# Order of the opening, loads of the weights and the last norm in a sparse-attention and expert layer

### What does this kernel compute?

```python
q, k, v = (x @ W.T + b for W, b in ((Wq, bq), (Wk, bk), (Wv, bv)))      # 16 heads of 8
scores = x @ Wks + bks                                                  # one per key
idx = top_k(where(causal, scores, -inf), 64); idx = minimum(idx, pos)   # per query
att = softmax(q . k[idx] / sqrt(8)) . v[idx]
x1 = layernorm(x + att @ Wo.T + bo)
p = softmax(x1 @ gate_w.T); top, sel = top_k(p, 2)
routed = sum over the two e of: (silu(top*x1 @ w1[e]) * (top*x1 @ w3[e])) @ w2[e]
shared = (silu(x1 @ w1s) * (x1 @ w3s)) @ w2s
y = layernorm(x1 + shared + routed)                                     # no scale or offset
```

### Which lines change?

- The zeroing of the bias rows comes first on VectorE, and their load before that of wq on ScalarE's queue. The inputs in token order (xn) and bo are loaded ahead of the queries' spread. Some memsets change place or engine.
- In turns 0 and 1 the candidates of the next round, and their projection, come ahead of the later query blocks (queries(s, 1), split_q(s, 1)).
- The weights w1, w3 and w2 come in nine pieces, one a turn from turn 4; each piece of w1 and w3 has a semaphore, and is split from turn 6 (before: 7) on.
- The first norm's shift is computed on GpSimd from a mean negated on VectorE; in the experts' loop GpSimd takes the product of step 1 before unit 1's deviation.
- Unit 1's turn, logits and gates come a step sooner; unit 0's second norm is applied on ScalarE.
- Unit 1's down-projection goes to two banks, and its second norm runs by halves of two tiles.

```diff
 sync:
             for s in range(SEQS):
                 sp.dma_start(xt_sb[:, s, tokens(1)], x_t[s][:, tokens(1)]).then_inc(xt_in[s][1], 16)
-            sp.wait_ge(qbd_zeroed, ZEROING)
+            for s in range(SEQS):
+                sp.dma_start(xn_sb[:, s], x[s].rearrange("(t p) c -> p t c", p=P)).then_inc(xn_in, 16)
+            sp.dma_start(bo_sb[:], bo.to_broadcast([P, C])).then_inc(bo_in, 16)
+            sp.wait_ge(bf_zeroed, 1)
...
+                sp.wait_ge(hl_zeroed, s + 1)
...
-            for dst, src in [(gate_w[:], gate_t), (w_in[:, 0], w1), (w_in[:, 1], w3), (w2_sb[:], w2)]:
-                sp.dma_start(dst, src).then_inc(weights_in, 16)
+            sp.dma_start(gate_w[:], gate_t).then_inc(gate_w_in, 16)
+            for n, (w, of) in enumerate(W_PIECES):
+                sp.wait_ge(a_done, HALVES * (LOAD_AT + n))
+                sp.dma_start(w_in[:, w, of], (w1, w3)[w][:, of]).then_inc(weights_in[n], 16)
+            for n, (_, of) in enumerate(W_PIECES[0:NE // W_PIECE]):
+                sp.wait_ge(a_done, HALVES * (LOAD_AT + len(W_PIECES) + n))
+                sp.dma_start(w2_sb[:, of], w2[:, of]).then_inc(w2_in, 16)
...
 gpsimd:
+            def shift_of(u, sets, negated, ready, done):
+                pool.wait_ge(negated, u + 1)
+                pool.wait_ge(ready, u + 1)
+                pool.tensor_tensor(shift[:, sets], minus_mean[:, sets], rstd[:, sets], ALU.mult).then_inc(done, 1)
...
-            pool.memset(qbd_hl[:, 1, FIRST:NBLK - 4].bitcast(F32), 0.0).then_inc(qbd_zeroed, 1)
+            pool.memset(vals[:], 0.0).then_inc(vals_zeroed, 1)
...
                 if i == 0:
                     begin(0)
-                    begin(1)
-                    pool.memset(vals[:], 0.0).then_inc(vals_zeroed, 1)
                     pool.wait_ge(vals_zeroed, 1)
                     spread_values(0, 1)
+                    begin(1)
                 if i == 1:
                     spread_values(1, 1)
+                    pool.memset(qbd_hl[:, 1, FIRST:NBLK].bitcast(F32), 0.0).then_inc(hl_zeroed, 1)
...
             for n in range(N_UP):
+                if n == NE + 4:
+                    inverse_deviation(0, 1, mv2_ready, 1, var2_done, rstd2_ready)
+                    shift_of(0, 1, negated2, rstd2_ready, shift2_ready)
+                if not is_shared(n):
+                    product(n)
                 if n == 1:
                     inverse_deviation(1, 0, mv_ready, UT, var_done, rstd_ready)
-                if n == NE + 4:
-                    inverse_deviation(0, 1, mv2_ready, 1, var2_done, rstd2_ready)
-                if not is_shared(n):
-                    product(n)
-            inverse_deviation(1, 1, mv2_ready, 1, var2_done, rstd2_ready)
+                    shift_of(1, 0, negated, rstd_ready, shift_ready)
+            for half in range(HALVES):
+                tiles = slice(2 * half, 2 * half + 2)
+                pool.wait_ge(last_mv_ready, half + 1)
+                pool.tensor_tensor(var[:, 1, tiles], mv[:, 1, tiles, 1], eps[:, tiles], ALU.add).then_inc(last_var_done, 1)
+                pool.wait_ge(last_var_done, half + 1)
+                pool.tensor_tensor(rstd[:, 1, tiles], var[:, 1, tiles], minus_half[:, tiles], ALU.pow).then_inc(last_rstd_ready, 1)
 tensor:
                 if i == 0:
                     turn(1, 1)
-                    queries(0, 1)
...
                 if i < TURNS and k + 2 <= NCAND:
                     project(s, k + 2)
-                if i == 1:
-                    queries(1, 1)
+                if i < SEQS:
+                    queries(i, 1)
...
+                if n == 2:
+                    turn_x1(1)
                 if n == 3:
-                    turn_x1(1)
-                if n == 4:
                     gate_logits(1)
                 down(n)
-                if n == 6:
+                if n == 5:
                     turn_gates(1)
 scalar:
-            act.dma_start(wq_in_sb[:], wq_t).then_inc(wq_in, 16)
             act.wait_ge(rows_zeroed, 1)
             act.dma_start(bias_rows[0:1, 0:KVS], b_kvs).then_inc(bias_in, 16)
             act.dma_start(bias_rows[0:1, KVS:KVS + C], bq.rearrange("c o -> o c")).then_inc(bias_in, 16)
+            act.dma_start(wq_in_sb[:], wq_t).then_inc(wq_in, 16)
...
-                    act.wait_ge(weights_in, 16 * N_WEIGHTS)
+                    act.wait_ge(weights_in[i - W_HI_AT], 16)
...
+                if n == NE + 5:
+                    norm2(0)
 vector:
             for i in range(TURNS + 2):
                 if i == 0:
+                    split_keys(0, 1)
                     candidates(1, 1)
+                    split_q(0, 0)
                     spread_bf(1)
...
                 if i == 0:
                     split_q(1, 0)
                     split_keys(1, 1)
-                    split_q(0, 1)
-                if i == 1:
-                    dve.memset(ones_head[:], 0.0).then_inc(ones_zeroed, 1)
-                    dve.wait_ge(ones_zeroed, 1)
-                    for j in range(GRP):
-                        dve.memset(ones_head[:, j, HS * j:HS * (j + 1)], 1.0).then_inc(ones_head_set, 1)
-                    split_q(1, 1)
                 if i < TURNS and k + 2 <= NCAND:
                     candidates(s, k + 2)
+                if i < SEQS:
+                    split_q(i, 1)
...
-            norm2_moments(1)
-            norm2(1)
+            for half in range(HALVES):
+                last_moments(half)
+            for half in range(HALVES):
+                last_norm(half)
```

More of the change, by code:

```diff
@@ L184, in post_ln_layer @@
         rstd = sb("rstd", [P, 2, UT])
-        shift = sb("shift", [P, UT])
+        minus_mean = sb("minus_mean", [P, 2, UT])
+        shift = sb("shift", [P, 2, UT])
         eps = sb("eps", [P, UT])
@@ L229, in post_ln_layer @@
         spread_bf_in, spread_hl_in = [sem("spread_bf_in0"), sem("spread_bf_in1")], [sem("spread_hl_in0"), sem("spread_hl_in1")]
-        first_in, later_in, weights_in = sem("first_in"), sem("later_in"), sem("weights_in")
+        first_in, later_in = sem("first_in"), sem("later_in")
+        weights_in = [sem(f"weights_in{n}") for n in range(6)]
+        gate_w_in, w2_in = sem("gate_w_in"), sem("w2_in")
         xt_in = [[sem(f"xt_in{s}_{part}") for part in range(2)] for s in range(SEQS)]
@@ L248, in post_ln_layer @@
         bq_rows_ready, bq_done, bq_ready = sem("bq_rows_ready"), sem("bq_done"), sem("bq_ready")
-        qbd_zeroed, wkvs_ready = sem("qbd_zeroed"), sem("wkvs_ready")
+        bf_zeroed, hl_zeroed, wkvs_ready = sem("bf_zeroed"), sem("hl_zeroed"), sem("wkvs_ready")
         bias_ready, bias_new_zeroed, bias_new_ready = sem("bias_ready"), sem("bias_new_zeroed"), sem("bias_new_ready")
@@ L264, in post_ln_layer @@
         gate_step, lsub_ready, gate_ready = sem("gate_step"), sem("lsub_ready"), sem("gate_ready")
+        half_done, last_z_ready, last_stats_done = sem("half_done"), sem("last_z_ready"), sem("last_stats_done")
+        last_mv_ready, last_var_done, last_rstd_ready = sem("last_mv_ready"), sem("last_var_done"), sem("last_rstd_ready")
+        last_y_ready = sem("last_y_ready")
+        negated, negated2, shift2_ready = sem("negated"), sem("negated2"), sem("shift2_ready")
         shared_ready, gated_g_ready, gated_u_ready = sem("shared_ready"), sem("gated_g_ready"), sem("gated_u_ready")
@@ L274, in post_ln_layer @@
         var2_done, rstd2_ready, routed_ready = sem("var2_done"), sem("rstd2_ready"), sem("routed_ready")
-        N_WEIGHTS = 4
         GROUP = P // GRP
@@ L282, in post_ln_layer @@
         SPREAD = 16 * SLOTS
-        ZEROING = 3
         IDLE = 5
@@ L290, in post_ln_layer @@
         W_PIECES = [(w, slice(e, e + W_PIECE)) for w in range(2) for e in range(0, NE, W_PIECE)]
-        W_HI_AT, W_LO_AT = 7, 8
+        LOAD_AT, W_HI_AT, W_LO_AT = 4, 6, 7
         def wait(eng, s, count):
@@ L347, in turned_bank, with down_bank @@
             return bank_kv[0] if u == 0 else bank_m
+        def down_bank(u, t):
+            if u == 0:
+                return bank_kv[0][:, t * C:(t + 1) * C]
+            return (bank_kv[1], bank_o)[t // 2][:, (t % 2) * C:(t % 2 + 1) * C]
         def logit_bank(u):
@@ L395, in _ @@
                                  ).then_inc(spread_hl_in[s], 16)
-                sp.dma_start(xn_sb[:, s], x[s].rearrange("(t p) c -> p t c", p=P)).then_inc(xn_in, 16)
-            sp.dma_start(bo_sb[:], bo.to_broadcast([P, C])).then_inc(bo_in, 16)
             sp.dma_start(wo_sb[:], wo_t).then_inc(wo_in, 16)
-            for dst, src in [(gate_w[:], gate_t), (w_in[:, 0], w1), (w_in[:, 1], w3), (w2_sb[:], w2)]:
-                sp.dma_start(dst, src).then_inc(weights_in, 16)
+            sp.dma_start(gate_w[:], gate_t).then_inc(gate_w_in, 16)
[5 more added lines that the diff above has]
+                sp.dma_start(w2_sb[:, of], w2[:, of]).then_inc(w2_in, 16)
             for u in range(UNITS):
@@ L412, in _ @@
             half = TILES // UNITS
[L413 to L418, removed]
+            sp.wait_ge(y_ready, 1)
```

(92 more changed lines are left out.)

### What does the profiler show before the change?

The page is one execution under the profiler, slowest core; times in us unless marked ns, Lnnn a source line. Parts: engine busy times, 40 slices in busy tenths (PEclk is TensorE's granted clock), DMA queues, the critical chain, the costliest instruction groups (busy, mean ns, idle before and its releaser), DMA issues. The chain is left out here.

```text
span 148.3 us, 4877 instructions; the slowest of 8 cores (141.2 to 148.3 us)
## 1 busy us (share of the span) xinstructions
PE 125.5 (85%) x2031; PEld 94.6 (64%) x2031; DVE 99.6 (67%) x260; ACT 58.2 (39%) x129; POOL 57.2 (39%) x76
## 2 busy tenths in 40 slices
PE   6499649999839999999989979968999698999800
PEld 1574417667427776767777757758888586888700
DVE  6656554488613799779893993697099618999252
ACT  2234352345502356654492634335439403313100
POOL 8507961618101014444621000057244604594630
PEclk9999995699975899999999999999999999999995
DMA  6700164647900000000000005940000049402002
GB/s 113 184 14 0 23 138 99 128 110 155 310 21 0 7 0 7 4 4 4 4 2 4 4 9 114 303 153 0 4 0 0 0 115 286 173 2 71 0 0 71
DMA packets 12153, 9.78 MB, mean 66 GB/s; under 512 B 6354, under 2 KB 9684, under 8 KB 12132
## 3 DMA queue, kind: packets, MB, share of 16 engines
q1 hardware_dynamic: 11840, 9.18, 22.9%
q10 hardware_dynamic: 292, 0.30, 0.9%
HBM read 7.77 MB, written 0.56 MB: 56 GB/s over the span
## 5 line engine op out<-in xcount | busy, mean ns | idle before, releaser
L475 POOL TENSOR_TENSOR hid<-probs,gated_u 128x512 f32<-128x512 f32 x16 | 20.3, 1281 | 19.0 <-ACT probs L916 18.7
L1025 DVE TENSOR_REDUCE rowmax<-bank_a 128x4 bf16<-128x512 f32 x32 | 20.5, 682 | 5.1 <-PE bank_a L526 4.9
L869 ACT ACTIVATE probs<-bank_b 128x512 f32<-128x512 f32 x32 | 17.3, 594 | 13.7 <-PE bank_b L526 13.7
L526 PE MATMUL bank_kv<-w_sb,hid 128*128 128x128 f32 x144 | 19.4, 278 | 2.0 <-POOL hid L475 2.0
L526 PEld LDWEIGHTS bank_kv<-w_sb,hid 128*128 128x128 f32 x144 | 18.2, 191 | 4.0 <-POOL hid L475 3.1
L916 ACT ACTIVATE probs<-gated_g 128x512 f32<-128x512 f32 x16 | 10.1, 630 | 23.3 <-DVE gated_g L1129 23.3
L442 POOL TENSOR_SCALAR perm<-table_later,wins 128x64 f32<-128x64 f32 x12 | 5.4, 447 | 30.6 <-DVE beats L1018 30.6
L526 PE MATMUL bank_b<-qbd_hl,kt_hi 32*128 32x256 f32 x128 | 16.6, 338 | 0.0
L526 PEld LDWEIGHTS bank_o<-probs,vals 128*32 128x32 f32 x512 | 8.6, 116 | 9.5 <-issue 8.8
L526 PE MATMUL bank_a<-q_hl,w_hi 128*128 128x512 f32 x36 | 12.0, 414 | 0.6 <-DVE gated_u L1132 0.6
L526 PE MATMUL bank_b<-q_hl,w_hi 128*128 128x512 f32 x36 | 12.0, 415 | 0.3 <-DVE gated_u L1132 0.3
(11 more groups left out here) (144 smaller groups left out, 294.9 us busy)
## 6 DMA issues: line engine op xcount, KB each, us to landing
gate_b<-gate_dram SPq DMA_DIRECT2D x16, 256.0 KB, 5.5
gate_b<-in_w SPq DMA_DIRECT2D x2, 576.0 KB, 7.0
qbd_hl<-q_hl SPq DMA_DIRECT2D x8, 112.0 KB, 2.2
w_sb<-in_w SPq DMA_DIRECT2D x1, 576.0 KB, 9.4
xn_sb<-in_x SPq DMA_DIRECT2D x2, 256.0 KB, 3.9
out_y<-xn_sb SPq DMA_DIRECT2D x4, 128.0 KB, 1.9
xt_sb<-in_x_t SPq DMA_DIRECT2D x2, 192.0 KB, 5.1
table_later<-in_consts ACTq DMA_DIRECT2D x1, 224.0 KB, 4.4
```

The lines of the kernel that those rows point to most:

```text
L475: pool.tensor_tensor(hid[:, n % 2, :], silu_g[:, n % 2], gated_u[:, n % 2], ALU.mult).then_inc(routed_ready, 1)
L526: return pe.matmul(out_, lhs, rhs, start=start, stop=stop, skip_group_check=True)
L869: act.activation(probs[:, i % 2, PER_BANK * g:PER_BANK * (g + 1)].rearrange("p h q -> p (h q)"), bank_b[g][:], ACT.Exp, scale=SCALE).then_ ...
L1025: dve.tensor_reduce(rowmax[:, i % 2, g], bank_a[g][:].rearrange("p (a j) -> p a j", a=PAIRS), AX_X, ALU.max).then_inc(max_ready, 1)
```

### How long did it take before?

| what | value |
|---|---|
| time, median of 3 runs | 152.91 us (150.55 to 153.8) |
| profiled execution's own time, its span | 150.12 us, 148.3 us |
| spans of the 8 cores | 141.2 to 148.3 us |
| TensorE (PE) busy, share of the span | 125.5 us, 85% |
| VectorE (DVE) busy | 99.6 us, 67% |
| ScalarE (ACT) busy | 58.2 us, 39% |
| GpSimd (POOL) busy | 57.2 us, 39% |

### What was predicted before the run?

The prediction took TensorE to bound the kernel and counted its waits on the slowest core: 2 + 0.3 + 1 + 1.5 + 0.65 + 1.3, near 6.8 us off the median of 152.9, so 146.0 us, between 141.5 and 149.8.

### Did it help?

The edit saved 7.2% of the run time.

The changed kernel took 140.69 us (139.65 to 141.86, four runs) against 152.35 us (150.55 to 153.8) before: a ratio of 0.928, 95% interval 0.910 to 0.946, or about 11 us less. The profiled execution took 141.49 us with a span of 139.6 us, on core 5; TensorE is busy for 120.4 us (125.5 before). The kernels' times in us are medians over all executions; the ratios and the cores' spans leave out those that ran in the chip's slower state, and without these the losses in the experiments come out 0.4 to 0.8 us larger and the gain of the new loads alone 2.1 us, not 3.1.

The account below looks back on a forecast made before the run.

Parts of the forecast that it names:

- The stops of the slowest core: Turn at 43 us: smaller, spaced weight loads remove a third of a 3.10 us TensorE stop without a releaser, 1 us.
- The experts: Start of the experts: TensorE's 1.64 us wait for the first gated product gives 1.5 us, unit 1's late gates 0.65.
- GpSimd's product: Start of the experts: the first gated product goes ahead of unit 1's deviation and the shift leaves VectorE, saving 1.5 us.
- late gates: Experts: unit 1's gates arrive late, TensorE loses only 0.65 us to that, and all of it goes.
- The opening: Before turns 1 and 2: copying candidates first removes most of TensorE's 1.13 and 2.13 us waits, 2 us; earlier bias rows 0.3.
- The end: After the last matmul: sum and norm by halves overlap other work, about 1.0 us; one store after the last norm, 0.3.

### Why was the prediction wrong?

The main cause of the measured gain is that stops of TensorE in turns 3 to 7, which differ from core to core, are all but gone, and that the experts take less time on every core. By the profiles, turns 3 to 7 took 20.3 to 27.9 us on the eight cores and take 20.0 to 21.3; the experts, from the first gated branch to the last gated product, took 43.7 to 47.6 and take 40.9 to 42.5. Between the slowest cores of the two profiles this makes 5.1 and 1.7 of 8.7 us. Behind the stops were two loads: bo, for which GpSimd waited ahead of the choice of keys, and the weights. With the loads of xn and bo put back alone the changed kernel took 7.7 us more, with the weights loaded whole again 4.4; with the experts' order and the gates' later step put back alone 7.3. The slowest and the fastest core stood 8.6 us apart before and stand 4.2 apart now. The forecast was 6.9 us less, to 146.0 us; measured were 11.7, to 140.69.

**The stops of the slowest core: the step that failed.** The prediction put the one stop that it read, 3.10 us without a releaser on core 3, down to the weights in flight, and credited a third of it, 1 us. Two things were wrong with that price. First, the stop cost 6.1 us and not 3.10: turns 3 to 7 took 26.4 us on this core and 20.3 on one without a stop, and the granted clock was 0.50 (1.2 of 2.4 GHz) for 6.8 us, from 0.7 us before the stop's end. Second, the wait for bo was put at nothing. On five other cores TensorE had waited 1.5 to 4.8 us for GpSimd's choice of keys, as GpSimd sat 5.0 to 8.67 us waiting for bo; on core 3 GpSimd waited 3.68 us for bo without stopping TensorE. The prediction said that other cores show stops like the 3.10 us one elsewhere; what they show is this wait, which has a releaser, and no other stop without one is over 0.5 us. The weights do cause the stop on core 3: with them whole again it came back at the same matmul on seven of eight cores. The change took away both, not a third of one. With xn and bo late and the weights whole together the kernel lost 8.0 us.

**The experts: mis-sized, for the same reason.** It counted 1.5 us for GpSimd's product and 0.65 us for late gates, both from core 3. From the first gated branch to the last, the cores took 40.8 to 44.7 us and take 37.9 to 39.5 (medians 41.3 and 38.1), so 3.2 us: the wait for the gates' turn (1.3 to 0.7 us) and the steps between were not counted. On cores whose gates took longer, TensorE had stood for up to 2.6 us, not 0.65. With that order put back the slowest core lost 7.7 us and the fastest 4.0. This run overstates the order's worth: it has GpSimd's shift ahead of the product as well, and its experts took up to 2.1 us longer than any before.

**The opening: right alone, given back in the sum.** Taking the next candidates ahead of the later query blocks was to save 2 us, and loading the bias rows earlier 0.3. With the later queries first again the kernel was 2.4 us slower, and turn 3's first maximum started at 32.5 us in place of 29.3 (medians of the cores). But it had started at 29.5 before: other edits of the opening spent the gain. With the new loads alone in the kernel before, that maximum starts at 30.7 us, so 1.2 us are theirs. The other 1.8 (from 30.7 to 32.5, where the candidates come late as well) may lie with the place of wq, for which TensorE now waits 1.0 to 2.4 us, as its load follows the bias rows', and with the memsets; these were not tried alone.

**The end: right in size, only partly in its way.** 1.3 us were forecast, 1.4 measured. The first half's sum does run under the last matmuls, for 0.41 us. But the second half's sum then waits for VectorE and starts 0.73 us after its matmuls end, and the first half's norm overlaps the second half's power by 0.12 us only. What got shorter, against the forecast, is the last power (1.01 to 0.70 us), and with it the norm after it (1.11 to 0.60).

**The sum.** On the slowest cores of the two profiles, turns 3 to 7 gave 5.1 us where 1 was forecast, the experts 1.7 where 2.15 was, the end 1.4 where 1.3 was, and the opening 0.6 where 2.3 was. That is 8.7 us; the median before is 2.2 us above its profiled execution, which was a mild one. That the fastest core gained 6.5 us, close to the forecast, is chance. The losses of the single parts (7.7, 7.3, 4.4, 2.4 us) add up to more than the gain, since with one part put back another core becomes the slowest. For the same reason the new loads alone gave only 3.1 us in the kernel before, though they brought turns 3 to 7 to 20.0 us on seven cores: cores with late gates, 2.6 us, and a longer opening then set the time.

Why transfers land later on some cores than on others, from one execution to the next, stays open, and so does what each of the two edits to the experts gave. That TensorE's stop without a releaser is a wait for instructions rests on the queues: with the weights whole it ended 1.25 to 1.59 us after an instruction packet on all seven cores. That this queue carries TensorE's instructions is inferred.

### What carries over to other kernels?

Where the time is that of the slowest of eight cores, read the waits of all cores, and price a wait on a DMA by the cores where it is longest: one core's profile understates it. Price a stop of TensorE by the length of its stage and not by the wait alone: here 3.10 us of standing cost 6.1, as the granted clock was half for 6.8 us. On an engine that works in program order, look for an operation that isn't urgent and waits for a load, ahead of one that is; issuing that load earlier, or putting the operation later, takes away a stop that differs by core. When two such stops compete for the slowest core, removing one shows only part of its worth.

### What did the runs show of the hardware?

- With 1.7 MB of weights in flight and the data queue at 65% of all 16 engines over 10 us, TensorE stopped for up to 2.6 us between the two passes of one matmul, and no instruction packet started in those 10 us; it went on 1.25 to 1.59 us after the end of one. With pieces of 192 KB a turn apart it did not stop, and the packet came 3.1 to 4.0 us ahead. "DMA: Bandwidth & Descriptors" of the Trainium skill, section "Issuing engines are not separate DMA queues", says that DMAs started by the scalar, sync or gpsimd engine all run on the same 16 DMA engines and interleave. The trace agrees as far as it goes, with one queue at 65% of all 16; that the instruction packets were held up on these same engines no run here shows by itself.
- TensorE's granted clock was 0.50 (1.2 of 2.4 GHz) for 6.8 us at the end of a stop of 3.10 us and after it; the stop and the clock together cost 6.1 us. With bo late, a stop of 3.02 us without a fall of the clock cost 3.7 us, and one of 3.18 us with 3.4 us at 0.50 cost 5.3.
- The 64 KB of bo, issued right behind xn and ahead of the weights, took 7.0 us to land on core 7 before.
- Equal sums of waits were not of equal worth: 3.5 us of waits in one order and 3.0 to 3.5 in the other left turn 3's first maximum 3.2 us apart.
